# Sixteen stores of y issued by GpSimd instead of SyncE in an eight-core attention and gating kernel

**Profile.** The page is one execution under the profiler, slowest core; times in us unless marked ns, Lnnn a source line. Parts: engine busy times, 40 slices in busy tenths (PEclk is TensorE's granted clock), DMA queues, the critical chain, the costliest instruction groups (busy, mean ns, idle before and its releaser), DMA issues.

```text
span 394.3 us, 8728 instructions; the slowest of 8 cores (386.0 to 394.9 us)
## 1 busy us (share of the span) xinstructions
PE 329.3 (84%) x2920; PEld 155.4 (39%) x2920; DVE 251.7 (64%) x400; ACT 207.9 (53%) x385; POOL 103.0 (26%) x85
## 2 busy tenths in 40 slices
PE   0137889499798799879999999999999999999762
PEld 0013433254354344334444444444444444444320
DVE  1319676849388568785583959495959585938621
ACT  0213365667687545543645656565656565647510
POOL 1014510506000044134062222222222222220444
PEclk9995999789999899998999999999999999999988
DMA  6989759999006226655549362826272527232312
GB/s 137 238 267 156 158 162 285 172 320 188 3 0 84 52 79 113 161 116 134 128 89 211 63 173 40 173 47 173 46 169 43 122 41 123 41 94 41 96 27 106
DMA packets 69771, 48.04 MB, mean 122 GB/s; under 512 B 55264, under 2 KB 59360, under 8 KB 69728
## 3 DMA queue, kind: packets, MB, share of 16 engines
q1 hardware_dynamic: 65568, 43.30, 45.8%
q0 software_dynamic: 4160, 4.19, 7.7%
HBM read 29.92 MB, written 8.39 MB: 97 GB/s over the span
## 4 chain that ended last, share of the span: by engine, by line
PE 57%; DMA 14%; ACT 10%; issue 8%; DVE 7%; POOL 2%; ACTq 0%; POOLq 0%; DVEq 0%; SPq 0%
PE P_A L629 51%; DMA wqkv_sb<-wqkv 5%; DMA stage<-wffnT 4%; ACT L496 3%; PE P_C L678 2%; PE P_T L665 2%; ACT E_sb L530 2%; ACT ln L496 2%; DMA x_sb<-x 1%; POOL s_bf L331 1%; DVE qkn L375 1%; DVE a_sb L417 1%; DMA qT_sb<-qkn 1%; DMA at_sb<-a_sb 1%; DVE sumsq L364 1%
## 5 line engine op out<-in xcount | busy, mean ns | idle before, releaser
L629 PE MATMUL P_A<-wqkv_sb,xnT 128*128 128x512 bf16 x768 | 180.4, 389 | 19.0 <-DMA wqkv_sb<-wqkv 9.7
L629 PEld LDWEIGHTS P_A<-wqkv_sb,xnT 128*128 128x128 bf16 x768 | 73.5, 99 | 107.4 <-issue 27.8
L331 POOL TENSOR_TENSOR s_bf<-s_bf,g_sb 128x512 bf16<-128x512 bf16 x32 | 37.5, 1173 | 213.4 <-DVE s_bf L429 197.2
L364 DVE TENSOR_REDUCE sumsq<-sq_sb 128x8 f32<-128x512 f32 x64 | 43.2, 677 | 40.8 <-ACT sq_sb L491 40.6
L629 PE MATMUL P_A<-wfs_sb,xnT 128*128 128x512 bf16 x256 | 60.5, 388 | 6.4 <-DVE qkn L375 6.3
L629 PE MATMUL P_A<-wproj_sb,at_sb 128*128 128x512 bf16 x256 | 61.3, 394 | 3.2 <-DMA at_sb<-a_sb 3.2
L491 ACT ACTIVATE sq_sb<-P_A 128x512 f32<-128x512 f32 x64 | 37.9, 593 | 29.9 <-PE P_A L629 27.1
L509 ACT CAST v_sb<-P_A 128x512 bf16<-128x512 f32 x32 | 18.6, 581 | 62.8 <-PE P_A L629 62.8
L375 DVE TENSOR_TENSOR qkn<-P_A,rstd 128x512 bf16<-128x512 f32 x64 | 43.4, 685 | 11.4 <-ACT rstd L502 8.8
L629 PEld LDWEIGHTS P_A<-wfs_sb,xnT 128*128 128x128 bf16 x256 | 24.6, 99 | 37.3 <-issue 10.2
L337 POOL TENSOR_TENSOR x_sb<-s_bf,x_sb 128x512 f32<-128x512 bf16 x32 | 37.7, 1181 | 4.3
(11 more groups left out here) (37 smaller groups left out, 245.8 us busy)
## 6 DMA issues: line engine op xcount, KB each, us to landing
x_sb<-x SPq DMA_DIRECT2D x16, 512.0 KB, 4.7
stage<-wqkv SPq DMA_DIRECT2D x16, 512.0 KB, 9.8
y<-x_sb SPq DMA_DIRECT2D x16, 512.0 KB, 2.7
stage<-wffnT SPq DMA_DIRECT2D x8, 512.0 KB, 8.6
wqkv_sb<-wqkv POOLq DMA_DIRECT2D x2, 1024.0 KB, 16.2
wproj_sb<-wproj POOLq DMA_DIRECT2D x2, 1024.0 KB, 12.5
bprojf_sb<-bproj SPq DMA_DIRECT2D x1, 512.0 KB, 17.4
at_sb<-a_sb SPq DMA_TRANSPOSE x16, 3.1
```

Source lines behind the costliest of these rows:

```text
L331: ins = gpsimd.tensor_tensor(out=s_bf[t % 2][:, c], in0=s_bf[t % 2][:, c], in1=g_sb[t % NG][:, c], op=ALU.mult)
L364: return vector.tensor_reduce(out=sumsq[t % 4][:, i * 8:(i + 1) * 8], in_=sq_sb[slot_sq[(g, t)]][:, :].rearrange("p (h d) -> p h d", d=64) ...
L629: ins = tensor.matmul(out=P_A[bank_a[(n, t)]][:, :], lhsT=src[:, k * 128:(k + 1) * 128], rhs=w[:, k, c0:c0 + 512], start=(k == 0), stop=(k ...
```

**Old kernel.**

| what | us |
|---|---|
| median of 3 runs | 397.12 (396.9 to 399.1) |
| the profiled execution's own time | 396.7 |
| span of its slowest core | 394.9 |
| spans of its 8 cores | 386.0 to 394.9 |
| PE busy (page: span 394.3) | 329.3 (84%) |
| DVE, ACT, POOL busy | 251.7, 207.9, 103.0 |

**Reference program.**

```python
# x: (4, 4096, 1024) f32; 16 heads of 64; windows of 64 tokens
xn = layernorm(x)
q, k, v = split(xn @ W_qkv)                  # per window and head
q, k = layernorm(q) * gamma + beta, layernorm(k) * gamma + beta
a = softmax((q * SCALE) @ k.T) @ v           # within a window
s = a @ W_proj + b_proj
g = silu(xn @ sign(weight).T)
y = x + s * g
```

**Patch.** Each `y.t` leaves SP's list and stands in GpSimd's list behind `ga1.t`, the second half of the addition of tile t. GpSimd waits there for its own addition, issues the store and goes on. The other entries keep their order on both lists; the loads of x still wait for the stores, and SP still waits for all stores at the end.

```diff
 POOL_ORDER = """
-gm0.1 gm1.1 ga0.1 ga1.1 gm0.2 ga0.2 gm1.2 ga1.2 gm0.3 ga0.3 gm1.3 ga1.3 gm0.4 ga0.4 gm1.4 ga1.4 gm0.5 ga0.5 gm1.5
...
-ga1.14 gm0.15 ga0.15 gm1.15 ga1.15
+y.0 gm0.1 gm1.1 ga0.1 ga1.1 y.1 gm0.2 ga0.2 gm1.2 ga1.2 y.2 gm0.3 ga0.3 gm1.3 ga1.3 y.3 gm0.4 ga0.4 gm1.4 ga1.4 y.4
...
+y.12 gm0.13 ga0.13 gm1.13 ga1.13 y.13 gm0.14 ga0.14 gm1.14 ga1.14 y.14 gm0.15 ga0.15 gm1.15 ga1.15 y.15
 """
 SP_ORDER = """
...
-stq.11 stf.4 stf.5 stf.6 stf.7 stq.12 stq.13 stq.14 stq.15 x.5 dq.4 dk.4 da.0 dx.5 da.1 dq.5 y.0 da.2 x.6 dk.5 dx.6
-y.1 da.3 x.7 dx.7 dq.6 y.2 da.4 dk.6 x.8 y.3 x.9 da.5 dx.8 dq.7 y.4 x.10 dk.7 da.6 dx.9 y.5 x.11 dq.8 dk.8 da.7 y.6
...
-da.11 y.10 dx.14 dq.13 dk.13 da.12 y.11 dx.15 dq.14 dk.14 da.13 y.12 dq.15 dk.15 da.14 y.13 da.15 y.14 y.15
+stq.11 stf.4 stf.5 stf.6 stf.7 stq.12 stq.13 stq.14 stq.15 x.5 dq.4 dk.4 da.0 dx.5 da.1 dq.5 da.2 x.6 dk.5 dx.6 da.3
+x.7 dx.7 dq.6 da.4 dk.6 x.8 x.9 da.5 dx.8 dq.7 x.10 dk.7 da.6 dx.9 x.11 dq.8 dk.8 da.7 dx.10 x.12 dq.9 dk.9 da.8 dx.11
...
+dk.14 da.13 dq.15 dk.15 da.14 da.15
 """
...
-    CG = {k: i + 1 for i, k in enumerate(k for k in pool if k[0][0] != 'd')}
+    CG = {k: i + 1 for i, k in enumerate(k for k in pool if k[0][0] not in 'dy')}
...
-                elif name == 'y':
-                    sync.wait_ge(done_g, CG[('ga1', t)])
-                    sync.dma_start(out=y_d[t * 128:(t + 1) * 128, :], in_=x_sb[t % NX][:, :]).then_inc(y_stored[t % NX], 16)
...
             for name, t in pool:
+                if name == 'y':
+                    gpsimd.wait_ge(done_g, CG[('ga1', t)])
+                    gpsimd.dma_start(out=y_d[t * 128:(t + 1) * 128, :], in_=x_sb[t % NX][:, :]).then_inc(y_stored[t % NX], 16)
+                    continue
```

More of the change, by code:

```diff
@@ L96 @@
 dv0.0 dv1.3 gs.0 ws.0 ws.1 ws.2 ws.4 ws.5 ws.6 dp0.10 ws.8 ws.9 ws.10 dp1.14 ws.12 ws.13 ws.14 gm0.0 ga0.0 gm1.0 ga1.0
-gm0.1 gm1.1 ga0.1 ga1.1 gm0.2 ga0.2 gm1.2 ga1.2 gm0.3 ga0.3 gm1.3 ga1.3 gm0.4 ga0.4 gm1.4 ga1.4 gm0.5 ga0.5 gm1.5
-ga1.5 gm0.6 ga0.6 gm1.6 ga1.6 gm0.7 ga0.7 gm1.7 ga1.7 gm0.8 ga0.8 gm1.8 ga1.8 gm0.9 ga0.9 gm1.9 ga1.9 gm0.10 ga0.10
-gm1.10 ga1.10 gm0.11 ga0.11 gm1.11 ga1.11 gm0.12 ga0.12 gm1.12 ga1.12 gm0.13 ga0.13 gm1.13 ga1.13 gm0.14 ga0.14 gm1.14
-ga1.14 gm0.15 ga0.15 gm1.15 ga1.15
+y.0 gm0.1 gm1.1 ga0.1 ga1.1 y.1 gm0.2 ga0.2 gm1.2 ga1.2 y.2 gm0.3 ga0.3 gm1.3 ga1.3 y.3 gm0.4 ga0.4 gm1.4 ga1.4 y.4
+gm0.5 ga0.5 gm1.5 ga1.5 y.5 gm0.6 ga0.6 gm1.6 ga1.6 y.6 gm0.7 ga0.7 gm1.7 ga1.7 y.7 gm0.8 ga0.8 gm1.8 ga1.8 y.8 gm0.9
+ga0.9 gm1.9 ga1.9 y.9 gm0.10 ga0.10 gm1.10 ga1.10 y.10 gm0.11 ga0.11 gm1.11 ga1.11 y.11 gm0.12 ga0.12 gm1.12 ga1.12
+y.12 gm0.13 ga0.13 gm1.13 ga1.13 y.13 gm0.14 ga0.14 gm1.14 ga1.14 y.14 gm0.15 ga0.15 gm1.15 ga1.15 y.15
 """
@@ L104 @@
 x.0 x.1 c.0 x.2 x.3 stq.0 stq.1 c.1 stq.2 stq.3 stq.4 stq.5 stq.6 stq.7 stf.0 stf.1 stf.2 stf.3 x.4 stq.8 stq.9 stq.10
-stq.11 stf.4 stf.5 stf.6 stf.7 stq.12 stq.13 stq.14 stq.15 x.5 dq.4 dk.4 da.0 dx.5 da.1 dq.5 y.0 da.2 x.6 dk.5 dx.6
-y.1 da.3 x.7 dx.7 dq.6 y.2 da.4 dk.6 x.8 y.3 x.9 da.5 dx.8 dq.7 y.4 x.10 dk.7 da.6 dx.9 y.5 x.11 dq.8 dk.8 da.7 y.6
-dx.10 x.12 dq.9 dk.9 da.8 y.7 dx.11 x.13 dq.10 dk.10 da.9 y.8 dx.12 x.14 dq.11 dk.11 da.10 y.9 dx.13 x.15 dq.12 dk.12
-da.11 y.10 dx.14 dq.13 dk.13 da.12 y.11 dx.15 dq.14 dk.14 da.13 y.12 dq.15 dk.15 da.14 y.13 da.15 y.14 y.15
+stq.11 stf.4 stf.5 stf.6 stf.7 stq.12 stq.13 stq.14 stq.15 x.5 dq.4 dk.4 da.0 dx.5 da.1 dq.5 da.2 x.6 dk.5 dx.6 da.3
+x.7 dx.7 dq.6 da.4 dk.6 x.8 x.9 da.5 dx.8 dq.7 x.10 dk.7 da.6 dx.9 x.11 dq.8 dk.8 da.7 dx.10 x.12 dq.9 dk.9 da.8 dx.11
+x.13 dq.10 dk.10 da.9 dx.12 x.14 dq.11 dk.11 da.10 dx.13 x.15 dq.12 dk.12 da.11 dx.14 dq.13 dk.13 da.12 dx.15 dq.14
+dk.14 da.13 dq.15 dk.15 da.14 da.15
 """
```

**Predicted.** The prediction took TensorE to set the time between 200 and 360 us, leaving changes only in the fill and at the end: 397.1 - 1.0 + 1.1 = 397.2 us, between 395.3 and 399.4.

**Effect.** Slower: a run takes 0.94% more time than it did.

The changed kernel took 400.91 us (median) against 397.57 us for the kernel before. In some executions, the profiled one of the kernel before among them, the cores of one die run longer at a lower granted clock; the ratio leaves these out and is 1.0094, 95% interval 1.0070 to 1.0118, so some 3.7 us more. The prediction was 397.2 us, within 395.3 to 399.4.

A forecast was written before the change was run, and what follows sets the result against it.

The forecast's parts named there:

- Step 1: Stretch from 200 to 360 us: TensorE sets the time, so moving sixteen issues off SP's queue is worth nothing.
- Step 2: Fill, 155 to 175 us: store issued by GpSimd starts 1.0 us earlier; 1.0 of TensorE's 2.9 us wait counted back.
- Step 3: End, last store: GpSimd's issue of 0.93 replaces 0.33, 0.6 us more, plus half a us for later landing.
- The other side: Fill and end: stores sharing DMA engines with transposes take some 3 us longer, loads slip, 400.5 us; slower given 0.23.

**Why the prediction was wrong.**

**The main cause.** Two stores in the pipeline's fill left the places among the transposes that SP's list had given them and made late what TensorE waits for there; and the last store ends later. With the stores of tiles 0 and 1 alone put back on SP, the stretch between the transposes of q for tiles 5 and 8 went from 83.3 us back to 79.9 (79.8 before the change), and the ratio to the kernel before fell from 1.0094 (1.0070 to 1.0118) to 1.0021 (0.9985 to 1.0057), though fourteen stores were still issued by GpSimd. For the store of tile 1 it is the order, not the engine: in the kernel before, with all stores on SP, putting the store of tile 1 one place ahead of the transpose of the normed x of tile 6 gave 1.0078 (1.0051 to 1.0105).

**How it works.** In the old list the store of tile 1 stood behind that transpose, and the transpose landed in 3.0 to 3.1 us on every core. Issued by GpSimd as soon as its data are ready, the store moves at the same moment; with the store of tile 0 left on SP and this one on GpSimd the transpose took 4.5 to 6.2 us. The transpose feeds TensorE's next matmuls; the load of tile 7, which waits for the store, had time to spare (started up to 21.3 us behind the transpose of q for tile 5, it brought TensorE no new wait, and in the changed kernel it started at 19.8 to 21.0). The Trainium skill, page "DMA: Bandwidth & Descriptors", section "Issuing engines are not separate DMA queues", says that DMAs issued from different engines share the same DMA engines and interleave; the trace agrees, with 4.5 to 6.2 us against 3.0.

In the changed kernel itself the store of tile 0 weighs more. GpSimd starts it 0.6 us after its addition (SP 0.1), so the transpose of the attention output of tile 2 follows 0.4 to 0.5 us behind it and not 0.9 to 1.0. It landed after 3.4 to 5.8 us instead of 2.8 to 4.6, and the load of tile 6 behind it landed 9.6 us after that addition on average instead of 7.9. VectorE normed tile 6 late, and TensorE's wait for VectorE before the scores of tile 4 grew from 0.3 to 1.45 us on average, its wait for the transpose of tile 6 from 1.2 to 1.85. With the store of tile 0 alone back on SP the first wait was 0.2 to 0.3 us on every core, but the transpose, no longer late, ran beside the store of tile 1, and its wait grew to 2.7 to 4.4 us: one collision hides the other.

**Step 1, the late stretches: right.** The prediction held that sixteen issues fewer on SP are worth nothing where TensorE sets the time. Between the transposes of q for tiles 8 and 15 every core took 138.1 us before and after (to 0.1 us).

**Step 2, the fill: wrong in sign.** The prediction let the store of tile 1 start 1.0 us earlier and counted that 1.0 as gained. The store did start earlier (on core 6 15.7 instead of 17.1 us behind the transpose of q for tile 5), but the stretch grew by 3.5 us. The step failed in four places. It priced an earlier transfer as a gain without asking what else was on the DMA engines in that moment. It left out the store of tile 0, which starts later and not earlier by GpSimd. It took the 2.9 us wait of TensorE near 175 us for the price of the late load of tile 7, by its place behind it; that wait is 2.9 us on every core of every kernel here, also where this load came later or sooner, so it wasn't there to be saved. And it left out the clock: the pause of TensorE before the first q of tile 6 grew from between 1.2 and 2.2 us to between 3.0 and 3.7, and behind it the granted clock fell to 1.2 GHz on all eight cores, where it had fallen on none at this place. On core 6 eight matmuls took 3.43 instead of 1.89 us, 1.5 us. A longer pause of about 2 us and a fall of about 1.5 make up the 3.5.

**Step 3, the end: right in kind, too small.** Forecast were 1.1 us (0.6 for a longer issue, 0.5 for the landing); measured were 1.53 (4.64 instead of 3.11 us from the last addition to the end). On core 6 against core 3 before the parts were others: 0.5 because GpSimd waits 0.56 us for its own addition, where SP followed within 0.08; 0.3 for the landing (2.9 instead of 2.6 us); and 0.7 because the span ends 1.1 us after the landing, not 0.4, with GpSimd's closing drain running until 0.9 us after it. The issue itself took 0.595 us and not the 0.93 read from the weight loads. With the last store alone back on SP the end took 3.02 us.

**The other side.** The strongest way to a slower kernel that the prediction named was stores that share the DMA engines with transposes, take some 3 us longer each and make the loads of the fill and the end late, at 400.5 us. The sharing came true, and for the store of tile 0 the late load too. But the stores as a whole hardly slowed (median landing 3.0 us instead of 2.7), and what the store of tile 1 made late was a transpose, which the prediction did not name. That 400.5 us lies so near the measured 400.91 is in part luck.

**What stays open.** The share of the store of tile 0 by itself wasn't measured: no run has it alone on GpSimd, and with it back on SP the store of tile 1 alone gave the full loss. With the transpose of the attention output of tile 2 put behind the load of tile 6, the store of tile 0 by GpSimd still took 3.3 to 3.8 us to land, the last store 2.9 to 3.1; why is not shown. That the clock falls because of the longer pause is argued from rows; no run changed the clock by itself, and the rows aren't clean: in two other runs pauses of 2.7 to 3.0 us went without the fall on five cores, and in a third one of 2.0 us had it.

**What to carry to other kernels.**

A place in a DMA queue is also a schedule: here a store that stood behind a transpose left it alone. Before a transfer is freed to start as soon as its data are ready, look in the fill for transfers that TensorE waits for in the same microseconds, and price what becomes late, not only what becomes early. A wait behind a late load is its price only if it changes when the load does; and a last store belongs on the engine whose end the program sees soonest.

**What the runs showed of the hardware.**

- A transpose of 128x1024 bf16 that lands in 3.0 us alone took 4.5 to 6.2 us beside a 512 KB store issued by GpSimd in the same moment, and 3.6 to 5.2 behind one on SP.
- A store by GpSimd cost 0.56 us of waiting for GpSimd's own last addition and 0.595 us of issue; SP started 0.08 us after that addition and took 0.33.
- Behind the last store GpSimd's closing drain ended 0.9 us after the landing; with the last store on SP the span ended 0.3 to 0.4 us after it.
- A pause of 3.0 to 3.7 us in two parts, with matmuls of 0.45 us between, was followed by a granted clock of 1.2 GHz on all eight cores; pauses of 1.2 to 2.2 us at the same place in the kernel before were not. Other runs are mixed: 2.7 to 3.0 us without the fall on five cores, 2.0 us with it on one.
